# Second cross attention of a two-layer perceiver: first mask loaded in the mixture before it, GpSimd's clearing of the sums moved behind the first scores

**Profiler page.** The page is one execution under the profiler, slowest core; times in us unless marked ns, Lnnn a source line. Parts: engine busy times, 40 slices in busy tenths (PEclk is TensorE's granted clock), DMA queues, the critical chain, the costliest instruction groups (busy, mean ns, idle before and its releaser), DMA issues. The chain is left out here.

```text
span 1723.1 us, 27852 instructions
## 1 busy us (share of the span) xinstructions
PE 1610.2 (93%) x9460; PEld 762.2 (44%) x9471; DVE 1039.0 (60%) x1683; ACT 511.3 (30%) x771; POOL 100.7 (6%) x82
## 2 busy tenths in 40 slices
PE   6999998999899889999999799999999899989997
PEld 2333333222343376666665433333222244476775
DVE  6677777999756541111111599988979945652223
ACT  2434324788413310000000211113658612200000
POOL 2000001000002010000000400000200001010001
PEclk9999989999999989999999999989999999989999
DMA  4442442221046967666661512320412021238996
GB/s 165 149 148 111 166 164 81 53 61 37 0 130 126 202 229 252 234 241 228 231 234 50 167 66 106 107 91 18 165 39 78 0 86 32 99 121 325 325 327 230
DMA packets 73564, 244.48 MB, mean 142 GB/s; under 512 B 7344, under 2 KB 20544, under 8 KB 53536
## 3 DMA queue, kind: packets, MB, share of 16 engines
q1 hardware_dynamic: 64896, 224.62, 39.4%
q10 hardware_dynamic: 6048, 10.69, 1.7%
q0 software_dynamic: 2560, 8.39, 1.4%
HBM read 218.24 MB, written 35.91 MB: 147 GB/s over the span
## 5 line engine op out<-in xcount | busy, mean ns | idle before, releaser
L1527 ACT ACTIVATE BIG<-banks 128x1024 f32<-128x1024 f32 (+5 forms) x320 | 282.2, 934 | 113.7 <-PE banks L1481 112.9
L1058 DVE CUSTOM_DVE_ANT_0 BIG<-banks,MASK,MX 128x512 bf16<-128x512 f32 (+5 forms) x384 | 229.2, 655 | 65.5 <-issue 37.2
L2062 PEld LDWEIGHTS banks<-KF,BIG 128*128 128x128 f32 x1792 | 226.9, 191 | 14.1 <-issue 14.1
L2062 PE MATMUL banks<-KF,BIG 128*128 128x160 f32 (+1 forms) x1792 | 229.4, 289 | 2.4 <-DVE KF L1785 2.0
L676 PE MATMUL banks<-KF,XN 32*128 32x512 f32 (+4 forms) x1280 | 200.0, 633 | 19.6 <-issue 7.9
L2090 PE MATMUL banks<-BIG,PB 128*128 128x512 f32 x448 | 202.9, 600 | 0.0
L1474 PE MATMUL banks<-XN,KF 32*128 32x512 f32 (+4 forms) x1280 | 183.3, 600 | 6.6 <-ACT BIG L1527 5.3
L1051 DVE TENSOR_REDUCE MXW<-banks 128x2 f32<-128x1024 f32 x128 | 150.3, 1216 | 49.2 <-PE banks L687 48.1
L1577 DVE TENSOR_TENSOR PB<-PB,BIG 128x2048 f32<-128x2048 f32 (+5 forms) x78 | 164.7, 2111 | 12.7 <-ACT BIG L1527 10.2
L1441 PE MATMUL banks<-BIG,V 128*32 128x512 f32 (+4 forms) x1280 | 157.6, 561 | 4.6 <-ACT BIG L1527 2.4
L651 PE MATMUL banks<-WV,XNT 128*128 128x512 f32 x320 | 161.6, 626 | 0.0
(11 more groups left out here) (290 smaller groups left out, 1425.3 us busy)
## 6 DMA issues: line engine op xcount, KB each, us to landing
BIG<-in_L0f_w SPq DMA_DIRECT2D x64, 1024.0 KB, 4.8
BIG<-in_L1f_w SPq DMA_DIRECT2D x48, 1024.0 KB, 5.7
BIG<-in_mask_q SPq DMA_DIRECT2D x16, 1024.0 KB, 10.9
CT<-in_ctx SPq DMA_DIRECT2D x9, 1024.0 KB, 4.7
XNT<-in_ctx SPq DMA_DIRECT2D x8, 1024.0 KB, 6.2
k_saved<-KF SPq DMA_DIRECT2D x32, 256.0 KB, 2.7
v_saved<-V SPq DMA_DIRECT2D x24, 256.0 KB, 2.4
KF<-k_saved SPq DMA_DIRECT2D x24, 256.0 KB, 3.4
```

The source lines that it names most:

```text
L1058: last = v.tensor_tensor_reduce(m.JUNK[:, 2 * half + e, k0:k1], pair[:, e, k0:k1], bias, 1.0, mx, ALU.add, ALU.max, mx)
L1527: a.activation(m.PE_[:, s % NP, 2 * half:2 * half + 2, q0:q1], m.pair[(2 * s + half) % 3][:, :, q0:q1], ACT.Exp).then_inc(exp_ready, 1)
L2062: last = t.matmul(out, W1[k][:, d, f * P:(f + 1) * P], XE[:, d, :], start=d == 0, stop=d == DC - 1)
```

**Old kernel.**

- time, median of 3 runs: 1734.44 us (1731.98 to 1742.55)
- the profiled execution: time, span: 1724.91 us, 1723.1 us
- busy, share of the span: PE, DVE, ACT, POOL: 93%, 60%, 30%, 6%
- last key projection in the mixture (L2109): ends at 959.8 us
- last gather of the mixture (L1938), issued: 957.00 us
- the mixture's last matmul (L2115): ends at 969.85 us
- first mask load (L521), issued: 971.40 us
- GpSimd's clears (L959, L960): 975.38 to 985.47 us
- GpSimd's key copies (L973) in the first pass: 12, 0.61 or 0.62 us each, from 998.21 us on
- VectorE, its share of 990 to 1030 us: 36.51 of 40 us, TensorE 40.00 of 40 us

**Reference program.**

```python
# x (1, 512, 512), ctx_1024 (1, 8192, 512), mask_Bx1xSxS2_ik1 (1, 1, 512, 8192) int32
x = x + xattn0(layernorm(x), ctx_1024, mask_BxS2_bk0, ...)
x = x + attn0(layernorm(x), ...)
x = x + ffn0(layernorm(x), ...)                 # 8 experts, top 2: "first mixture"
def _L1_xattn_ref(q, k, v, mask, ...):          # H=16 heads, D=32
    Q = (q @ Wq.T + bq)...; K = (k @ Wk.T + bk)...; V = (v @ Wv.T + bv)...
    scores = jnp.einsum('bhqd,bhkd->bhqk', Q, K) / jnp.sqrt(jnp.float32(D))
    scores = jnp.where(mask == 1, jnp.float32(-1000000000.0), scores)
    attn = jax.nn.softmax(scores, axis=-1)
    out = jnp.einsum('bhqk,bhkd->bhqd', attn, V)
    return out... @ Wo.T + bo
x = x + _L1_xattn_ref(layernorm(x), ctx_1024, ctx_1024, mask_Bx1xSxS2_ik1, ...)
x = x + attn1(...); x = x + ffn1(...)
return x
```

**Patch.** The first mask's load leaves the start of the second cross attention; the sync engine issues it in the mixture, once all four key chunks are projected from the memory that it overwrites, and waits there for its landing. `mask_loaded` is raised in advance in its place. GpSimd clears the sums only after `scores_taken` has counted the two half steps of the first quad.

```diff
@@ row_maxima
     if begun:
-        further.update({context_loaded: 16, k_projected: DC, k_read: DC, keys_final: DC})
+        further.update({mask_loaded: 16, context_loaded: 16, k_projected: DC, k_read: DC, keys_final: DC})
     B = to_raise(m, dyn, further)
@@ row_maxima, sync
             if S:
                 S.load_x(sp)
-            if dyn:
+            if dyn and not begun:
                 load_mask(0)
@@ row_maxima, gpsimd
             if not dyn:
                 return 1
+            if begun:
+                pool.wait_ge(scores_taken, 2 + PRE + B)
             for c in range(DC):
                 g.memset(m.PSUMS[c], 0.0).then_inc(zeroed, 1)
             g.memset(m.OACC[:, :, :], 0.0).then_inc(zeroed, 1)
@@ mixture, sync
+            if following:
+                b = bass.ds(sp.value_load(m.CTL[0:1, following.count + 1:following.count + 2], min_val=0, max_val=NB - 1), 1)
+                sp.wait_ge(next_keys, DC)
+                sp.dma_start(m.MI[:, :, :], m.d["mask_q"][b].rearrange("a p t k -> (a p) t k")).then_inc(next_loaded, 16)
+                sp.wait_ge(next_loaded, 80)
```

**Estimate beforehand.** TensorE's first scores wait for VectorE's last query chunk, which after the change waits for TensorE's query projection. 4.9 us less waiting plus 1.2 us from the clock, about 6 of 1734.4 us, gives 1728.4 us, between 1721.5 and 1735 us.

**After the run.** New time over old: 0.9968, so close to no change.

| | before | after |
|---|---|---|
| time, median of 20 runs | 1730.08 us (1725.49 to 1742.55) | 1724.53 us (1717.71 to 1731.81) |
| ratio after / before, 95% interval | | 0.9968, 0.9953 to 0.9984 |
| the profiled execution: time, span | 1724.91, 1723.1 us | 1719.24, 1717.5 us |

The kernel is faster by 0.32% (0.16 to 0.47%), 5.5 us. Its 1724.53 us lie in the predicted range of 1721.5 to 1735 us.

The account below looks back on a forecast made before the run.

Parts of the forecast that it names:

- What held TensorE up: Start of second cross attention: bias before VectorE's last query chunk, 3.28 us late, took 7.49 us, about 1.9 without clears.
- What bounds it afterwards: Last query chunk waits for TensorE's projection until 979.32 us; first scores near 981.3 us, 4.9 us earlier.
- The clock: First quad: pause shrinks to about 2 us, clock of 0.53 may stay high, winning some 1 to 1.5 us.
- The new mask load: Mixture's end: issued about 960 us, lands some 5 us later, before the last matmul at 969.85 us, delays nothing.
- The way to a slower kernel: First pass: clears hold up row maxima by up to 10.1 us, giving 1738.5 us; slower by over 1%: chance 0.02.
- That the gain lasts to the end: From the first scores to the kernel's end TensorE is busy almost throughout, so the shift of about 6 us should last.

**Why the prediction was right.**

The prediction gave 1728.4 us and a gain of about 6 us, as 4.9 us less waiting before the first scores of the second cross attention and about 1.2 us from a higher clock. Measured were 1724.53 us against 1730.08 us over 20 runs each, a ratio of 0.9968 (0.9953 to 0.9984), which is 5.5 us. The forecast time is 3.9 us too high because it starts from 1734.44 us, the median of three runs, where 20 runs gave 1730.08 us; the gain is what was forecast well. In the trace the gain is 6.62 us by the second quad (a quad is one step of the first pass: four heads' scores of 128 queries and the key projections behind them). The main cause is that VectorE, which makes the mask bias and finishes the four query chunks, no longer keeps TensorE waiting for the last two chunks: the first scores start 11.11 us after the first query projection matmul instead of 16.04 us, and the pause of TensorE ahead of them is 1.93 us instead of 6.86.

- **What held TensorE up.** Said: the bias stands before the last two query chunks in VectorE's order, started 3.28 us late for the mask, and took 7.49 us because GpSimd was clearing memory. Right. With the clears moved alone, the bias took 1.68 us, still after a wait of 3.29 us for the mask; the prediction had taken 1.9 us for a bias without clears, four times the median length of 0.48 us, but one of its four instructions follows the other after 0.42 us (1.68 / 4). Beside the clears of 2.07 us single ones took up to 2.10 us. The Trainium skill, SBUF — State Buffer, section "SBUF: two separate sides", says of the ports that VectorE and GpSimd share that the one that starts first has them for its whole instruction and "the other fully blocks". The traces agree that each holds the other: in the kernel before, the four bias instructions took 7.49 us, near the length of the clears beside them, and GpSimd's clear of `NMX`, 1.81 us there, took 2.05 us in the changed kernel, where the bias ran beside it.
- **What bounds it afterwards.** Said: the last query chunk can't be done before TensorE has projected it, 9.18 us after the first matmul, so the first scores start at 981.3 us in the old kernel's count, which is 11.2 us after that matmul. Measured 11.11 us, and the step from the last query chunk's end to the first scores stayed at 1.14 us. This bound is also why the halves don't add up, a point that the prediction didn't make: with the clears moved alone the first scores came after 11.08 us (time ratio 0.9972, 0.9951 to 0.9992), with the early mask load alone after 11.09 us (0.9967, 0.9942 to 0.9991). The end of the bias, 13.59 us after that matmul, had to come down to some 8.5 us: with the early load alone it was 7.93 us, and VectorE still waited 0.65 us for TensorE before the last chunk. Taking out the 5.8 us that the clears cost is enough (7.79 us); so is the start 3.4 us earlier, behind which the bias took 5.20 instead of 7.49 us. With both, VectorE waited 2.34 us, and the time shows nothing for the second remedy.
- **The clock.** Said: after the long pause the clock was 0.53, and with a short one the first quad may be faster by 1 to 1.5 us, taken as 1.2. It was 1.69 us: the first quad took 4.67 us before and takes 2.98 us now, at a granted clock of 1.00. The eight score matmuls gave 0.95 us of it (the key projections start 1.07 instead of 2.02 us after them), as the prediction had it; the key projections behind them gave 0.74 us (1.91 instead of 2.65 us to the second quad), where the sum had 0.2 us. That the clock makes the quad slow, not the transfers under way: with 4.45 us of matmuls of no use put into the old pause, the eight score matmuls took 1.14 us at a clock of 0.99 and the four projections behind them 3.64 instead of 1.98 us at 0.53, both at a DMA share of 1.02. That the shorter pause keeps the clock up is less firm. It stayed at 1.00 over the first quad in all three kernels with a pause of 1.90 to 1.93 us, one execution of each, and fell with 6.86 and with 2.54 us; but at the start of the second pass, after pauses of 2.34 to 2.38 us in six kernels, 8 us that followed had 0.96 or 0.99 in two of them and 0.50 or 0.51 in four.
- **The new mask load.** Said: issued at about 960 us, landed 5 us later, holds nothing back. It was issued at 958.59 us and took 4.9 us. The mixture's end took 24.37 us instead of 24.31.
- **The way to a slower kernel.** The clears might have held up the row maxima as they had held up the bias, for up to 10.1 us. They didn't: with clears of 1.81 us beside them these instructions took at most 0.752 us, as before. Their scores come from the PSUM banks and only the mask from SBUF, and the bias reads and writes SBUF alone. The same holds for the query chunks, which also read PSUM: 0.73 to 0.75 us with a clear beside them and without. By the same section of the Trainium skill's page, SBUF — State Buffer, VectorE contends for the shared ports in its two-port modes, or with two SBUF inputs against a GpSimd instruction that reads SBUF. The traces agree as far as they go: the instructions with one input in PSUM weren't held; no run here shows which mode the bias ran in.
- **That the gain lasts to the end.** Said: the shift should last. At the start of the second pass 6.61 us are left of 6.62. In the two profiled executions 3.2 us of it are missing 60 us later, where the changed kernel's clock was 0.50 for 8 us and the other's 0.99. That loss doesn't follow the change: with the early load alone, whose first quads are as early, the clock there was 0.96 and 6.41 us were kept, and in the old kernel with five extra matmuls, whose second quad is as late as before, it was 0.51 and 3.0 us were lost. The 20 runs of each kernel give 5.5 us (2.8 to 8.1), in which all 6.6 us fit; a small loss behind the first pass can't be ruled out within that interval.

**What to carry to other kernels.**

When an engine's last task before a handover waits for several things, write down the end time of each, counted from a common event: removing the later ones pays only down to the next that is left, here TensorE's own query projection, and two remedies that each reach it are worth one. A GpSimd clear beside the bias, which works from SBUF to SBUF, held one instruction of 0.48 us for up to 2.10 us; beside VectorE's instructions that read PSUM it cost nothing here, so this kernel's clears belong there. Count what a pause costs together with the slow clock after it: 4.9 us less waiting brought 1.7 us more.

**What was not expected of the hardware.**

- The clock fell even after a rest that extra matmuls had cut to 2.54 us: it was still 0.99 over the first eight matmuls and 0.53 over the next 3.6 us. After the rests of 1.90 to 1.93 us in three kernels (the change, and each of its halves) it stayed at 1.00 over the first quad. A pause of 2.34 to 2.38 us at the start of the second pass, with no transfers to speak of (DMA share 0.00 to 0.02), was followed by a low clock of different length in different kernels.
- The matmul of 128x512 in f32 that was added counts as two instructions in the trace and takes 0.87 us (10.46 us for 12), twice what had been reckoned.
- GpSimd's clears of 128x2048 f32 took 1.81 us beside the row maxima and 2.07 us beside the bias, so the bias held GpSimd as well.
